# Two-layer graph attention: weights loaded and split first, the first weight product in three waves, one projection moved

## The diff under test

The first layer's weights are loaded ahead of the first tokens, transposed ahead of them and split ahead of them. The first product of the weights (`make_first_m`) runs over its terms in three waves, each with its own wait, and its two halves of rows lie in two banks instead of one. In the first layer, `project(0, 3)` and its two splits stand before the second queries and not before the first score. The first score of a layer waits for the last stored y only at its third bank. The second layer's m is made as before.

```diff
-        m_bank = [scores[:, 0, :], tp[:, 0, :]]
+        m_halves = [scores[:, 0:2, 0:D], tp[:, 0, :].rearrange("p (k i) -> p k i", k=K)]
 ...
+            load_w(0)
             load_x(0)
-            load_w(0)
             load_x(1)
 ...
-            keys_round(0, 0)
             wT_round(0, 0)
             wT_round(0, 1)
+            keys_round(0, 0)
             keys_round(0, 1)
             m_round(0)
 ...
             keys_round(0, 7)
+            wh_round(0, 3)
             store_y(0, 1)
             store_y(0, 2)
             store_y(0, 3)
             for l in range(L):
                 last = l == L - 1
                 round_y(l, 0, 0)
-                wh_round(l, 3)
+                if l > 0:
+                    wh_round(l, 3)
                 step(l, 0, 0, values=False, finishing=False)
 ...
-            keys_rest(0, 0)
             wT_rest(0, 0)
             wT_rest(0, 1)
+            keys_rest(0, 0)
 ...
             keys_rest(0, 7)
+            wh_rest(0, 3)
             store_y(0, 1)
             store_y(0, 2)
             store_y(0, 3)
             for l in range(L):
                 last = l == L - 1
-                wh_rest(l, 3)
+                if l > 0:
+                    wh_rest(l, 3)
 ...
+            def make_first_m():
+
+                (a_hi, a_lo), (b_hi, b_lo) = wT(0, 0), wT(0, 1)
+                pe.wait_ge(wT_hi_ready, 2)
+                for k in range(K):
+                    rows = slice(k * P, (k + 1) * P)
+                    for m in range(K):
+                        nc.tensor.matmul(m_halves[0][:, k, :], a_hi[:, m, rows], b_hi[:, m, :], start=(m == 0),
+                                         stop=False)
+                pe.wait_ge(wT_split, 1)
+                for k in range(K):
+                    rows = slice(k * P, (k + 1) * P)
+                    for m in range(K):
+                        nc.tensor.matmul(m_halves[0][:, k, :], a_lo[:, m, rows], b_hi[:, m, :], start=False,
+                                         stop=False)
+                pe.wait_ge(wT_split, 2)
+                for k in range(K):
+                    rows = slice(k * P, (k + 1) * P)
+                    for m in range(K):
+                        mm = nc.tensor.matmul(m_halves[0][:, k, :], a_hi[:, m, rows], b_lo[:, m, :], start=False,
+                                              stop=(m == K - 1))
+                mm.then_inc(m_ready, 1)
 ...
             def score(l, s, b):
                 g = l * T + s
                 pe.wait_ge(yT_split, g + 1)
                 if isinstance(s, int) and s == 0:
                     pe.wait_ge(keys_split, (l + 1) * U)
-                    pe.wait_ge(y0_stored, (l + 1) * C)
-                    pe.wait_ge(y1_stored, (l + 1) * C)
                 for c in range(C):
+                    if isinstance(s, int) and s == 0 and c % 2 == 0:
+                        pe.wait_ge(y0_stored, (l + 1) * C - 1 + c // 2)
+                        pe.wait_ge(y1_stored, (l + 1) * C - 1 + c // 2)
 ...
+            transpose_w(0)
             transpose_x(0, 0)
-            transpose_w(0)
             for _ in range(STAY_WARM):
                 nc.tensor.transpose(tp[:, 1, 0:P], ident[:], ident[:])
             transpose_x(0, 1)
-            make_m(0)
+            make_first_m()
             transpose_x(0, 2)
             transpose_x(0, 3)
             project(0, 0)
 ...
             transpose_w(1)
             transpose_x(0, 6)
             transpose_x(0, 7)
+            project(0, 3)
             queries(0, 1)
             queries(0, 2)
             queries(0, 3)
             for l in range(L):
-                project(l, 3)
+                if l > 0:
+                    project(l, 3)
                 score(l, 0, 0)
                 project(l, 4)
```

More of the change, by code:

```diff
@@ L365, in m_round @@
                 act.wait_ge(m_ready, l + 1)
-                nc.scalar.copy(m_hi[:, l, :, :], by_k(m_bank[l])).then_inc(m_hi_ready, 1)
+                nc.scalar.copy(m_hi[:, l, :, :], m_halves[l]).then_inc(m_hi_ready, 1)
             def keys_round(l, u):
@@ L542, in m_rest @@
                 dve.wait_ge(m_hi_ready, l + 1)
-                nc.vector.tensor_tensor(m_lo[:, l, :, :], by_k(m_bank[l]), m_hi[:, l, :, :].bitcast(F32),
+                nc.vector.tensor_tensor(m_lo[:, l, :, :], m_halves[l], m_hi[:, l, :, :].bitcast(F32),
                                         ALU.subtract).then_inc(m_split, 1)
@@ L799, in make_m @@
                 for k in range(K):
-                    rows, dst = slice(k * P, (k + 1) * P), m_bank[l][:, k * D:(k + 1) * D]
+                    rows, dst = slice(k * P, (k + 1) * P), m_halves[l][:, k, :]
                     for m in range(K):
```

## What the kernel has to compute

```
x: (2048, 256)   adj: (2048, 2048) of 0 and 1   W_stack: (2, 256, 512)
h = x
for W in W_stack:
    Wh, Ws = split(h @ W, 2, axis=-1)
    a = softmax(Wh @ Ws.T, axis=-1) * adj
    h = leaky_relu(a @ Wh + h, 0.01)
out = layernorm(x + h)          # no scale, no shift, eps 1e-5
```

## The kernel as it stood

| | |
|---|---|
| time, median of 3 runs | 433.69 us (433.25 to 434.17) |
| the profiled execution's own time | 432.91 us |
| its span | 431.1 us |
| busy: PE / DVE / ACT / POOL | 419.5 / 330.6 / 213.9 / 236.8 us |
| granted TensorE clock, mean | 0.997 |

### One profiled run, no edit

The page is one execution under the profiler, slowest core; times in us unless marked ns, Lnnn a source line. Parts: engine busy times, 40 slices in busy tenths (PEclk is TensorE's granted clock), DMA queues, the critical chain, the costliest instruction groups (busy, mean ns, idle before and its releaser), DMA issues.

```text
span 431.1 us, 8132 instructions
## 1 busy us (share of the span) xinstructions
PE 419.5 (97%) x2234; PEld 360.3 (84%) x2234; DVE 330.6 (77%) x626; ACT 213.9 (50%) x507; POOL 236.8 (55%) x273
## 2 busy tenths in 40 slices
PE   8999999999999999999999989999999999999994
PEld 7888888888888888888788878888888888888894
DVE  2635798888888887888555569898888888888965
ACT  4523466545454545445433345564655555555550
POOL 2100157656565656565551005787777777777672
PEclk9999999999999999999999999999999999999998
DMA  8402767676666666665500067675866676767401
GB/s 285 203 0 52 204 192 206 197 197 187 198 187 196 187 198 188 190 193 180 173 2 0 17 194 206 191 223 157 248 197 207 192 209 185 212 178 217 145 12 39
DMA packets 33399, 71.62 MB, mean 166 GB/s; under 512 B 8800, under 2 KB 12896, under 8 KB 29280
## 3 DMA queue, kind: packets, MB, share of 16 engines
q1 hardware_dynamic: 27424, 63.20, 48.9%
q10 hardware_dynamic: 5952, 8.13, 7.2%
HBM read 36.70 MB, written 2.10 MB: 90 GB/s over the span
## 4 chain that ended last, share of the span: by engine, by line
PE 86%; DVE 6%; POOL 3%; ACT 2%; issue 1%; ACTq 0%; POOLq 0%; DVEq 0%
PE pv L913 25%; PE pv L923 13%; PE scores L881 13%; PE scores L882 13%; PE scores L883 13%; PE scores L859 2%; PE scores L861 2%; PE scores L860 2%; DVE bank_max L568 2%; ACT scores L432 2%; POOL probsT_lo L276 2%; DVE probs L590 1%; PE tp L821 1%; PE pv L841 1%; PE pv L840 1%
## 5 line engine op out<-in xcount | busy, mean ns | idle before, releaser
L276 POOL TENSOR_TENSOR probsT_lo<-probsT,probsT_hi 128x512 fp32r<-128x512 f32 x124 | 161.2, 1327 | 5.8 <-ACT probsT_hi L414 5.8
L913 PE MATMUL pv<-wh,probsT_hi 128*128 128x512 f32 x496 | 135.0, 394 | 0.3 <-ACT probsT_hi L414 0.3
L432 ACT ACTIVATE scores<-scores,neg_max 128x512 f32<-128x512 f32 x128 | 84.4, 660 | 95.3 <-DVE neg_max L573 95.3
L271 POOL TENSOR_TENSOR yT_lo<-yT,yT_hi 128x256 fp32r<-128x256 f32 x32 | 23.8, 743 | 143.7 <-ACT yT_hi L395 143.7
L881 PE MATMUL scores<-keys_hi,yT_hi 128*128 128x512 f32 x256 | 100.0, 391 | 2.1 <-DVE probs L590 2.1
L568 DVE TENSOR_REDUCE bank_max<-scores 128x1 f32<-128x512 f32 x128 | 86.7, 687 | 19.7 <-PE scores L883 19.5
L590 DVE TENSOR_TENSOR probs<-scores,adj_sb 128x512 f32<-128x512 f32 x128 | 82.6, 685 | 24.3 <-ACT scores L432 23.6
L883 PE MATMUL scores<-keys_hi,yT_lo 128*128 128x512 f32 x256 | 100.1, 391 | 0.0
L882 PE MATMUL scores<-keys_lo,yT_hi 128*128 128x512 f32 x256 | 100.1, 391 | 0.0
L913 PEld LDWEIGHTS pv<-wh,probsT_hi 128*128 128x128 f32 x496 | 86.6, 189 | 13.4 <-issue 0.5
L923 PEld LDWEIGHTS pv<-wh,probsT_lo 128*128 128x128 f32 x512 | 77.9, 189 | 11.6 <-POOL probsT_lo L276 1.4
(11 more groups left out here) (85 smaller groups left out, 369.8 us busy)
## 6 DMA issues: line engine op xcount, KB each, us to landing
adj_sb<-in_adj_dram SPq DMA_DIRECT2D x32, 1024.0 KB, 5.2
moved<-probs SPq DMA_DIRECT2D x372, 64.0 KB, 2.0
moved<-probs ACTq DMA_DIRECT2D x124, 64.0 KB, 2.7
out_dram<-normed SPq DMA_DIRECT2D x16, 128.0 KB, 4.9
moved<-in_L_gnn_W_stack_dram SPq DMA_DIRECT2D x2, 512.0 KB, 6.1
x_all<-in_x_dram SPq DMA_DIRECT2D x2, 512.0 KB, 5.3
x_all<-in_x_dram SPq DMA_DIRECT2D x1, 768.0 KB, 7.5
x_all<-in_x_dram SPq DMA_DIRECT2D x1, 256.0 KB, 2.9
```

What stands on the lines that cost most here:

```text
L271: nc.gpsimd.tensor_tensor(yT_lo[:, b, :, :], yT[:, s, :, :], yT_hi[:, b, :, :].bitcast(F32), ALU.subtract).then_inc(yT_split, 1)
L276: nc.gpsimd.tensor_tensor(probsT_lo[:, j, :], probsT[:, j, :], probsT_hi[:, j, :].bitcast(F32), ALU.subtract).then_inc(probsT_split, 1)
L432: nc.scalar.activation(scores[:, c, :], scores[:, c, :], ACT.Exp, bias=neg_max[:, b:b + 1], accum_out=bank_sum[:, b, c:c + 1]).then_inc(ex ...
L913: nc.tensor.matmul(pv[:, b, :], hi, wh[:, m, :], start=first and i == 0, stop=False)
```

## A guess before measuring

TensorE was taken to set the pace in the first 31 us, so only its gaps could be saved: 0.48 + 0.94 - 0.6 = 0.8 us. Taken from 433.69 this gave 432.9 us, range 432.2 to 433.6.

## On the chip

Run time stayed within half a per cent, down by 0.23%.

The changed kernel took 432.54 us (median of 12 runs, 432.14 to 433.54), the kernel before 433.72 us (median of 12, 432.68 to 434.26). The ratio is 0.9977, 95% interval 0.9967 to 0.9987: 1.0 us less, between 0.56 and 1.43 (one minus the ratio, times 433.72). A copy of it, timed later on another occasion, gave 0.9989 (0.9980 to 0.9998), 0.5 us less. So the gain is real and small, half a microsecond to one. Most of the difference between the two comparisons lies in the kernel before, which took 433.72 us in the first and 433.25 in the second; the changed kernel took 432.54 and 432.64.

What follows compares the result with a forecast made beforehand.

Steps and rivals of the forecast that it cites:

- two gains: TensorE idle time saved: 0.48 us before the first weight product, and 0.94 us before the second queries less about 0.6.
- carry-through: Savings ahead of the chain of scores, 0.8 us in sum, should last to the end of the kernel.
- slower case: Weights land no earlier than 5.08, TensorE idles 0.7 us, ten transposes run slowly: costs 1.7, 434.6 us; slower has chance 0.07.
- The opening: Before the first weight product: with weights first its operands are ready, so nearly all of 0.48 us idle is won.
- The estimate for the weights: At the start of the kernel: the first layer's weights land at about 4.4 us, just after warm-up ends at 4.36.
- the slow pace: Early TensorE transposes at warm-up speed, 0.23 instead of 0.11 us each, for ten transposes if the weights land late.
- The projection: Moved ahead of the second queries, its 1.43 us fills the 0.94 us idle there but uncovers about 0.6 us later.
- new gap: Before the first score, which waits for the low half of its query tile from GpSimd: about 0.6 us lost.
- old gap: Before the second queries, behind the remainders of the second layer's weights: 0.94 us of TensorE idle time, to be filled.
- gap before the first product: TensorE idle 0.48 us behind the second VectorE remainder of the transposed weights; nearly all of it to be won.
- sum of 0.8: Total saving ahead of the chain of scores: 0.48 + 0.94 - 0.6 = 0.8 us.

## Afterwards

### Why the prediction came out right on the time and wrong on one of its two gains

All eight profiled executions, in microseconds. "Between" runs from the start of the first product to the start of the first score; it and the last column are differences, and the span is given to 0.1 us only:

| kernel | first loaded | projection moved | product starts | first score | between | span | span after first score |
|---|---|---|---|---|---|---|---|
| before | tokens | no | 8.01 | 30.95 | 22.94 | 431.1 | 400.15 |
| waves alone | tokens | no | 7.15 | 30.07 | 22.92 | 430.0 | 399.93 |
| weights first and waves | weights | no | 8.41 | 31.33 | 22.92 | 431.3 | 399.97 |
| projection alone | tokens | yes | 8.52 | 30.85 | 22.33 | 431.0 | 400.15 |
| waves and projection | tokens | yes | 8.32 | 30.64 | 22.32 | 430.8 | 400.16 |
| changed, without waves | weights | yes | 8.31 | 30.63 | 22.32 | 430.7 | 400.07 |
| changed | weights | yes | 8.20 | 30.51 | 22.31 | 430.7 | 400.19 |
| changed, a copy | weights | yes | 8.62 | 30.93 | 22.31 | 431.1 | 400.17 |

**Main cause.** The part of the gain that returns in every trace is the moved projection: with it 22.31 to 22.33 us pass from the start of the first product to the first score, without it 22.92 to 22.94. That is 0.61 us, whatever stands in the opening, and 0.61 lies inside both intervals of the changed kernel (0.56 to 1.43 us, and 0.1 to 0.9 us for the copy). The times bear it out from the other side: the changed kernel with the projection and the waits of the first score put back took 433.06 us, ratio 1.0001 (0.9991 to 1.0011), so without the moved projection no gain is left. That interval lies apart from the changed kernel's 0.9967 to 0.9987 and overlaps the copy's 0.9980 to 0.9998.

**The time and the carry-through: right.** The prediction had 432.9 us (432.2 to 433.6); measured was 432.54. It argued that what is won ahead of the chain of scores carries through to the end. The last column shows it: the span ends 399.93 to 400.19 us behind the first score in all eight traces. In the reckoning of the slower case, 0.7 us idle and ten transposes at 0.12 us more come to 1.9 us and not to the 1.7 that it has.

**The opening: this step failed.** The prediction had the first product begin as soon as the transposes are through, "nearly all of 0.48 is won", so at about 7.5. It began at 8.20 to 8.62 in the four traces with weights first. The estimate for the weights was fair (about 4.4; they landed at 4.0 to 4.3), and their remainders were done by 7.4 to 7.6. But the step looked only at the operands of the product, and took it that TensorE would be through with the transposes as early as before. It was not: the transposes of the second pair of token tiles, which stand ahead of the product, started at 7.79 to 8.21, against 6.94 before, and the product follows their start by 0.41 us in all four traces. Two things made them late. They waited for their load: the weight loader stood idle for it for 0.23 us in the changed kernel and for 0.66 to 0.87 us in the other three. And the 18 transposes ahead of them (eight of weights, four of tokens, six that only keep TensorE busy) went slower: from their start at 4.15 to 7.79, less the wait, is 3.41 us in the changed kernel, and 3.0 to 3.1 in the other three, against 2.50 before (4.16 to 6.94, less 0.28). The prediction had the slow pace only for the case that the weights land late, and put it at nothing otherwise. That the order of loading sets the pace is not shown: with only the projection moved and tokens first, the same 18 transposes took 3.34 us.

With tokens first but the waves and the moved projection kept, the kernel took 432.28 us against 432.64 for a copy of the changed one: in that comparison loading the weights first wins nothing and may cost up to a few tenths. Behind weights that come first the waves wait for nothing, as predicted, and are worth nothing: 432.60 us without them. With tokens first the product did begin 0.47 and 0.61 us ahead of the last remainder in two traces, yet timed alone the waves could not be told from nothing (433.03 us, ratio 0.9997, 0.9986 to 1.0008).

**The projection: right mechanism, term too small.** The prediction took the idle time of 0.94 us, less a new gap of 0.6, as 0.34; the measured gain is 0.61. The new gap was sized well: from the last matmul of the queries (29.69, plus its 0.23 us) to the score at 30.51 are 0.59 us. What was too small is the old gap. An idle time counts from the modelled end of the transposes, but the modelled ends overlap the next instruction. The row of before:

```profile
19.26 1.04 PE L821 MATMUL tp<-ident,x_all 128*128 128x128 f32 x8
```

By starts, eight transposes begun at 19.26 left room for the next matmul at 20.06 (in the trace after, it follows their start by 0.80), and the queries came at 21.23: 1.17 us lost. The sum by starts is 1.17 - 0.59, less 0.09 because the projection now takes 1.52 instead of 1.43, plus 0.10 because the queries, which no longer start behind a wait, take 8.19 instead of 8.29: 0.59. The gap before the first product was understated in the same way: 6.94 + 0.41 is 7.35, so an estimated 0.66 us by starts instead of 0.48.

**What stays open.** The two errors pull opposite ways (0.48 forecast where nothing shows, 0.34 where 0.61 was measured), and that the sum of 0.8 hit a gain of 0.5 to 1.0 is in part luck. Whether the opening adds anything to 0.61 is not settled. Openings with tokens first scatter from 7.15 to 8.52. If time minus product start is constant (432.91 - 8.01 = 424.9 before), the medians of the kernel before, 433.18 to 433.72, stand for a product at 8.3 to 8.8, so its one trace was an early one; that is an estimate, and the other two traces without the moved projection have 424.65 and 424.71 for this difference. Timed by themselves, neither the projection (1.0002, 0.9989 to 1.0016) nor weights first with waves (1.0001, 0.9991 to 1.0011) could be told from nothing. The waves and the moved projection together, with tokens first, took 0.97 us less than the kernel before by the medians (ratio 0.9974, 0.9965 to 0.9983), more than the 0.15 and 0.20 us of each alone; why, no run shows.

### What to carry to other kernels

Before crediting an earlier operand, go through everything that stands ahead of its user in the engine's program and ask what each of those waits for: here the moved weights landed earlier, but the tokens behind them landed at 7.7 to 8.2 us instead of 6.5 to 7.9. Size a gap by the starts of the instructions around it, not by the idle time shown. When openings scatter by more than the effect, compare a stretch from a fixed point inside the program to another one, which repeated here to 0.02 us, and not single whole times.

### What the runs showed of the hardware

The bytes ahead of the second token part are the same in either order (256 and 512 KB). The Trainium skill, "DMA: Bandwidth & Descriptors", section "Queues, rings and completion order", says that each DMA engine takes the descriptors of a ring in order; by that alone one would expect the part to land at the same time. The traces do not bear that out as a time: counted from its issue at 1.74 us, and by the transposes that waited for it, it landed at about 6.5, 6.7, 7.4 and 7.9 us with tokens first and at 7.7, 7.9, 8.0 and 8.2 with weights first. In between, less was moved with weights first. The windows view of 4.0 to 6.5 us (length, busy times, granted clock, DMA share, GB/s), of the kernel before:

```profile
4.00:6.50 2.50, 2.50 (x16) 2.22 (x15) 0.63 (x1) 1.04 (x2) 1.23 (x2) 1.00 1.08 368
```

and of the changed kernel:

```profile
4.00:6.50 2.50, 2.50 (x13) 2.36 (x12) 0.59 (x1) 0.94 (x2) 1.88 (x2) 1.00 0.87 249
```

368 against 249 GB/s; the other three traces with tokens first have 324, 351 and 317, the other three with weights first 291, 276 and 315. But among the four with weights first the part landed earliest (7.7) where the least was moved in this stretch and last (8.2) where the most was, so this rate does not by itself explain the landing. Why the orders differ, no run here shows.

TensorE's early transposes took about 0.22 us each and later ones 0.11, in every trace, and the switch moved: in the trace of before, the six warm-keeping transposes took 0.82 us with the modelled end of the last, after the change 1.04, though the granted clock reads 1.00 in both stretches. The Trainium skill, "TensorE: Matmul & The Clock Gate", Part 1, names two levels of that clock, 1.2 and 2.4 GHz; the factor of two between the transposes agrees with it, the clock column of the early stretch does not.
